# Causal mask added on VectorE per head, and two PSUM copies moved to ScalarE

## The diff under test

The mask matmuls are left out. VectorE runs one `tensor_tensor_reduce` per head instead of one reduction per unit: it adds the mask (in bf16, from SBUF) to the scores in PSUM, negates, writes the sum to a scratch tile, and delivers the minimum as the negated maximum. The copy of the transposed maxima and the copy of the values go to ScalarE. The value bias is folded, once at the start, through the output weights into the output bias. The values move to another PSUM bank and are formed one slot later, and some waits move with them.

```diff
 def pe_max(i, g, u):
     if u == 0:
         o = bk[:].rearrange("p (h k) -> p h k", h=HG)
-        nc.tensor.matmul(o, identb[:], maskneg[:], start=True, stop=False, skip_group_check=True)
         for h in range(HG):
-            m = nc.tensor.matmul(o[:, h], q[:, p0 + h, 0:P], k[:, p0 + h, 0:P],
-                                 start=False, stop=True, skip_group_check=True)
+            m = nc.tensor.matmul(o[:, h], q[:, p0 + h, 0:P], k[:, p0 + h, 0:P], start=True, stop=True)
     else:
         o = bk[:].rearrange("p (h k) -> p h k", h=2)
-        nc.tensor.matmul(o[:, :, P:T], identb[:], maskneg[:, 0:2], start=True, stop=False,
-                         skip_group_check=True)
         for h in range(2):
             hh = p0 + 2 * (u - 1) + h
-            m = nc.tensor.matmul(o[:, h], q[:, hh, P:T], k[:, hh, :],
-                                 start=False, stop=True, skip_group_check=True)
+            m = nc.tensor.matmul(o[:, h], q[:, hh, P:T], k[:, hh, :], start=True, stop=True)
...
 def dve_reduce(i, g, u):
...
-    nc.vector.tensor_reduce(o, s, AX.X, ALU.max, negate=True).then_inc(max_done, 1)
+    alone(dve)
+    heads, size = (HG, P) if u == 0 else (2, T)
+    mask = maskneg[:].rearrange("p j k -> p (j k)")[:, T - size:T]
+    for h in range(heads):
+        at = h if u == 0 else 2 * u - 2 + h
+        m = nc.vector.tensor_tensor_reduce(
+            out=masked[:, u, h * size:(h + 1) * size], in0=bk[:, h * size:(h + 1) * size], in1=mask, scale=-1.0,
+            scalar=-MASKED, op0=ALU.add, op1=ALU.min,
+            accum_out=negm[:, g % 2, 0 if u == 0 else 1, at:at + 1])
+    m.then_inc(max_done, 1)
...
-def dve_mT(i, g):
-    dve.wait_ge(maxT_ps, 4 * i.v + g + 1)
-    need(dve, row_dma[g % 2], rows_ready(i, g) - 16)
-    nc.vector.tensor_copy(mT[:, g % 2], mid_bank[0:2 * HG, 0:P].bitcast(BF16)).then_inc(mT_sb, 1)
+def act_mT(i, g):
+    act.wait_ge(maxT_ps, 4 * i.v + g + 1)
+    need(act, row_dma[g % 2], rows_ready(i, g) - 16)
+    nc.scalar.copy(mT[:, g % 2], mid_bank[0:2 * HG, 0:P].bitcast(BF16)).then_inc(mT_sb, 1)
...
-def dve_values(i):
-    dve.wait_ge(v_ps, i.v + 1)
-    need(dve, pv_ps, 4 * (i.v - 2) + 4)
-    for j in range(2):
-        m = nc.vector.tensor_tensor(vaug[:, i.par, j, :, 0:HD],
-                                    v_bank[:, j * P:(j + 1) * P].rearrange("p (h d) -> p h d", h=H),
-                                    bv_s[:, i.phase].rearrange("p (h d) -> p h d", h=H), ALU.add)
-    m.then_inc(v_sb, 1)
+def act_values(i):
+    act.wait_ge(v_ps, i.v + 1)
+    need(act, pv_ps, 4 * (i.v - 2) + 4)
+    if isinstance(i.v, int) and i.v == 0:
+        act.wait_ge(kstack_ok, 2)
+    nc.scalar.copy(vaug[:, i.par].rearrange("p j h c -> p (j h) c")[:, :, 0:HD],
+                   v_bank.rearrange("p (s d) -> p s d", d=HD)).then_inc(v_sb, 1)
+def pe_fold():                      # once, behind transposes of the value biases (bvT)
+    pe.wait_ge(fold_sb, 3)
+    for n in range(3):
+        m = nc.tensor.matmul(fold_bank[n], bvT[:, n], wo_s[:, n], start=True, stop=True)
+    m.then_inc(fold_ps, 1)
+def dve_fold():
+    dve.wait_ge(fold_ps, 2)
+    for n in range(3):
+        nc.vector.tensor_tensor(bo_s[:, n], fold_bank[n], bo_s[:, n], ALU.add).then_inc(bo_ok, 1)
...
 def pe_slot(step, k):
...
     if im:
+        if gm == 0:
+            pe.wait_ge(v_sb, im.v + 1)
+        if gm == 2 and nxt:
+            pe.wait_ge(v_sb, nxt.v + 1)
         pe_max_T(im, gm)
...
-    if k == 1 and nxt:
+    if k == 2 and nxt:
+        if im:
+            pe.wait_ge(mT_sb, 4 * im.v + gm + 1)
         pe_v(nxt)
 def act_slot(step, k):
+    if k == 3 and nxt:
+        act_values(nxt)
     if io:
         act_oT(io, go)
     if ie:
         act_exp(ie, ge, 0)
+    if im:
+        act_mT(im, gm)
 def dve_slot(step, k):
     if cur:
         dve_reduce(cur, k, 0)
-    if im:
-        dve_mT(im, gm)
...
-    if k == 2 and nxt:
-        dve_values(nxt)
```

More of the change, by code:

```diff
@@ L69, in build @@
         pv_bank, pre_bank, mid_bank, post_bank = bank[4:8]
-        v_bank, lg_bank = post_bank[:, 0:T], post_bank[:, T:T + 2 * E]
+        v_bank, lg_bank = mid_bank[:, T:2 * T], post_bank[:, T:T + 2 * E]
         rank_bank, sum_bank = post_bank[:, T + 4 * E:T + 6 * E], post_bank[:, T + 6 * E:T + 7 * E]
+        fold_bank = [pv_bank[:, n * P:(n + 1) * P] for n in range(3)]
         x_all = sb("x_all", [P, NT, P])
@@ L93, in build @@
         identb = sb("identb", [P, P], BF16)
-        maskneg = sb("maskneg", [P, HG, P], BF16)
+        maskneg = sb("maskneg", [P, 2, P], BF16)
+        masked = sb("masked", [P, 3, 2 * T], BF16)
         ones = sb("ones", [P, P])
@@ L127, in build @@
         hn = sb("hn", [P, 2, 2, P])
+        bvT = hn[:].rearrange("p a j d -> p (a j) d")
         hT = sb("hT", [P, 2, T])
@@ L185, in build @@
         qkf_sb, split, v_sb = sem("qkf_sb"), sem("split"), sem("v_sb")
+        fold_ps, fold_sb, bo_ok = sem("fold_ps"), sem("fold_sb"), sem("bo_ok")
         stack_dma = [sem("stack_dma0"), sem("stack_dma1")]
@@ L438, in pe_slot @@
             if k == 3 and old:
-                if nxt:
-                    pe.wait_ge(v_sb, nxt.v + 1)
                 if oldest and oldest.phase == 1:
@@ L463, in pe_slot @@
                 pe_o3(older)
-            if k == 1 and older and (nxt or oldest and oldest.phase == 1):
+            if k == 1 and older and oldest and oldest.phase == 1:
                 pe.wait_ge(res, NRES * older.v + 1)
@@ L505, in act_qk, with pe_fold_T, act_fold @@
                                      bias=bqk_s[:, i.phase, t:t + 1]).then_inc(qkf_sb, 1)
+        def act_values(i):
[5 more added lines that the diff above has]
+                           v_bank.rearrange("p (s d) -> p s d", d=HD)).then_inc(v_sb, 1)
+        def pe_fold_T():
+            pe.wait_ge(later_ld, LATER)
+            for n in range(3):
+                m = nc.tensor.transpose(fold_bank[n], bv_s[:, n], ident[:])
+            m.then_inc(fold_ps, 1)
+        def act_fold():
+            act.wait_ge(fold_ps, 1)
+            for n in range(3):
+                nc.scalar.copy(bvT[:, n], fold_bank[n]).then_inc(fold_sb, 1)
+        def pe_fold():
+            pe.wait_ge(fold_sb, 3)
+            for n in range(3):
+                m = nc.tensor.matmul(fold_bank[n], bvT[:, n], wo_s[:, n], start=True, stop=True)
+            m.then_inc(fold_ps, 1)
+        def dve_fold():
+            dve.wait_ge(fold_ps, 2)
+            for n in range(3):
+                nc.vector.tensor_tensor(bo_s[:, n], fold_bank[n], bo_s[:, n], ALU.add).then_inc(bo_ok, 1)
         def act_part(i):
@@ L513, in act_slot @@
             cur, nxt, nxt2, old, older = (item(step, d) for d in (0, 1, 2, -1, -2))
-            (ie, ge), (io, go) = group(step, k, 2), group(step, k, 4)
+            (ie, ge), (io, go), (im, gm) = group(step, k, 2), group(step, k, 4), group(step, k, 1)
+            if k == 3 and nxt:
+                act_values(nxt)
             if io:
@@ L776, in dve_slot @@
             cur, nxt, nxt2, old, older, oldest, first = (item(step, d) for d in (0, 1, 2, -1, -2, -3, -4))
-            im, gm = group(step, k, 1)
             ranked, placing = oldest and oldest.phase == 1, first and first.phase == 1
@@ L1477, in _ @@
                                     pattern=[[-1, P]], channel_multiplier=1).then_inc(const_ok, 1)
-            nc.gpsimd.affine_select(out=maskneg[:], in_=maskneg[:], compare_op=ALU.is_ge, fill=MASKED, base=0,
-                                    pattern=[[0, HG], [-1, P]], channel_multiplier=1).then_inc(const_ok, 1)
+            nc.gpsimd.affine_select(out=maskneg[:, 1], in_=maskneg[:, 1], compare_op=ALU.is_ge, fill=MASKED, base=0,
+                                    pattern=[[-1, P]], channel_multiplier=1).then_inc(const_ok, 1)
             pool.wait_ge(const_ok, 11)
@@ L1516, in loaded @@
                 act.wait_ge(later_ld, LATER)
+                act_fold()
                 first()
@@ L1548, in loaded, with nothing, folded @@
                 dve.wait_ge(later_ld, LATER)
-            run_steps(dve, behind(dve_slot, -1, [loaded]), *RUNS[0])
+            def nothing():
+                pass
+            def folded():
+                dve.wait_ge(bo_ok, 3)
+            run_steps(dve, behind(dve_slot, -1, [loaded, *[nothing] * 4, dve_fold, folded]), *RUNS[0])
             dve_tables()
@@ L1561, in _ @@
             pe.wait_ge(small_ld, SMALL)
-            run_steps(pe, behind(pe_slot, 0, [lambda: pe.wait_ge(later_ld, LATER)]), *RUNS[0])
+            run_steps(pe, behind(pe_slot, 0, [pe_fold_T, pe_fold, lambda: pe.wait_ge(bo_ok, 3)]), *RUNS[0])
             pe_jobs()
```

## The program it belongs to

```python
for l in range(L):                                   # after a first attention block without biases on q, k, v
    h = _ln(x, ln1_w[l], ln1_b[l])
    q, k, v = (h @ w[l] + b[l] for w, b in ((wq, bq), (wk, bk), (wv, bv)))   # 16 heads of 8
    att = jnp.einsum('bhqd,bhkd->bhqk', q, k) * hd ** (-0.5)
    att = jax.nn.softmax(jnp.where(causal, att, -jnp.inf), axis=-1)
    y = jnp.einsum('bhqk,bhkd->bhqd', att, v)
    x = x + y.reshape(B, T, C) @ wo[l] + bo[l]
    h = _ln(x, ln2_w[l], ln2_b[l])
    x = x + (_token_moe if l % 2 == 0 else _seq_moe)(h, ...)
```

## The kernel as it stood

| | before |
|---|---|
| median of 3 runs (lowest to highest) | 1293.72 us (1292.19 to 1295.46) |
| the profiled execution's own time / its span | 1296.67 us / 1295.0 us |
| TensorE matmul busy | 1063.0 us, 82% |
| VectorE busy | 966.4 us, 75% |
| ScalarE busy | 711.1 us, 55% |
| GpSimd busy | 663.9 us, 51% |
| mean granted clock of TensorE | 0.957 of full speed |

### Profiler output for the unedited kernel

The page is one execution under the profiler, slowest core; times in us unless marked ns, Lnnn a source line. Parts: engine busy times, 40 slices in busy tenths (PEclk is TensorE's granted clock), DMA queues, the critical chain, the costliest instruction groups (busy, mean ns, idle before and its releaser), DMA issues. The chain is left out here.

```text
span 1295.0 us, 36482 instructions
## 1 busy us (share of the span) xinstructions
PE 1063.0 (82%) x10163; PEld 786.2 (61%) x10258; DVE 966.4 (75%) x3059; ACT 711.1 (55%) x1502; POOL 663.9 (51%) x986
## 2 busy tenths in 40 slices
PE   1788888888899888888369999178788888868997
PEld 0565555556666565656269999145455555547996
DVE  3789999999989999899533333178888989855665
ACT  1466566666666656655145655145566566644564
POOL 3345555555555777776721111555666767422332
PEclk9999999999999999999679999589999999988999
DMA  5332111111111221121022222233312212100000
GB/s 148 99 92 68 50 49 34 41 49 51 52 45 40 63 65 49 54 62 43 33 87 70 72 69 70 66 104 101 86 42 64 63 40 62 51 2 5 20 19 22
DMA packets 120792, 74.56 MB, mean 58 GB/s; under 512 B 7936, under 2 KB 115712, under 8 KB 120704
## 3 DMA queue, kind: packets, MB, share of 16 engines
q1 hardware_dynamic: 101536, 54.48, 15.1%
q10 hardware_dynamic: 15072, 10.61, 2.9%
q0 software_dynamic: 4096, 8.40, 2.2%
HBM read 22.21 MB, written 12.71 MB: 27 GB/s over the span
## 5 line engine op out<-in xcount | busy, mean ns | idle before, releaser
L489 ACT ACTIVATE prob<-bank 128x512 f32<-128x512 f32 x576 | 341.5, 597 | 264.1 <-PE bank L319 151.5
L560 DVE TENSOR_REDUCE negm<-bank 128x2 f32<-128x512 f32 (+1 forms) x576 | 388.6, 678 | 53.0 <-PE bank L297 43.1
L861 POOL TENSOR_SCALAR_AFFINE_SELECT prob<-prob 128x512 f32<-128x512 f32 x384 | 248.7, 650 | 168.3 <-ACT prob L489 166.5
L338 PE MATMUL bank<-prob,vaug 128*32 128x256 f32 (+1 forms) x3072 | 165.9, 334 | 1.5 <-POOL prob L861 1.2
L305 PE MATMUL bank<-stack 126*128 126x256 bf16 x768 | 149.2, 275 | 0.0
L324 PE MATMUL bank<-stack 128*128 128x256 bf16 x768 | 147.8, 273 | 0.9 <-ACT prob L489 0.9
L1152 POOL COPY w_job<-w_s 128x512 f32 x72 | 47.1, 655 | 192.2 <-PE bank L1122 183.5
L1133 PEld LDWEIGHTS bank<-w_job,prob 128*128 128x128 f32 x1152 | 139.7, 192 | 3.6
L1133 PE MATMUL bank<-w_job,prob 128*128 128x128 f32 x1152 | 139.9, 275 | 0.0
L1144 ACT ACTIVATE prob<-bank,b_job 128x256 f32<-128x256 f32 x288 | 118.2, 469 | 16.1 <-PE bank L1122 14.6
L338 PEld LDWEIGHTS bank<-prob,vaug 128*32 128x32 f32 x3072 | 80.8, 109 | 75.7 <-issue 43.2
(11 more groups left out here) (174 smaller groups left out, 1971.6 us busy)
## 6 DMA issues: line engine op xcount, KB each, us to landing
stack<-parts SPq DMA_DIRECT2D x288, 128.0 KB
w_s<-e_w ACTq DMA_DIRECT2D x32, 256.0 KB, 2.9
oT<-x_routed SPq DMA_DIRECT2D x40, 128.0 KB, 2.1
y_routed<-oT SPq DMA_DIRECT2D x40, 128.0 KB, 1.8
stack<-mT SPq DMA_DIRECT2D x192, 4.0 KB
out<-x_all SPq DMA_DIRECT2D x16, 128.0 KB, 1.8
b_all<-e_b ACTq DMA_DIRECT2D x2, 512.0 KB, 8.3
x_routed<-hk,x_at POOLq DMA_INDIRECT x64, 2.3
```

Source lines behind the costliest of these rows:

```text
L338: m = nc.tensor.matmul(o, w, (prob0, prob1)[kb][:, g % 2, h], start=kb == 0, stop=kb == 1, skip_group_check=True)
L489: nc.scalar.activation(o, s, ACT.Exp, scale=SCALE).then_inc(exp_done, 1)
L560: nc.vector.tensor_reduce(o, s, AX.X, ALU.max, negate=True).then_inc(max_done, 1)
L861: nc.gpsimd.affine_select(out=t, in_=t, compare_op=ALU.is_ge, fill=0.0, base=0, pattern=[[0, HG], [1, P]], channel_multiplier=-1).then_inc ...
```

## Measured

New time over old: 1.0281, so slower.

The changed kernel took 1331.36 us (median; 1326.03 to 1333.43), the kernel before in the same rounds 1294.59 us: ratio 1.0281, 95% interval 1.0247 to 1.0314. It is 37 us slower.

The account below looks back on a forecast made before the run. VectorE was taken to set the pace in the attention stages, with TensorE close behind. +25 us of VectorE time less 45 us of idle time won back gave -20 us: 1275 us, range 1238 to 1330.

Parts of the forecast that it names:

- +25 us of VectorE time: VectorE, attention stages: fused operations added against reductions, maxima copy and value adds removed; some +25 us over 192 groups.
- -45 us of idle time won back: VectorE's waits for TensorE, 55 us: about 45 expected back, as TensorE loses 81 us of mask matmuls.
- The price of the fused operations: VectorE: steps of about 0.20 and 0.33 us, plus a guessed 0.02 for each of eight accumulators per group.
- ScalarE takes the copies into slack: ScalarE takes over the copies, some 0.45 us per group, with no time added to the sum.
- The strongest way to the other side: Fused operations on VectorE each 0.05 us dearer: +77 us against 45 to 50 won back, about 1322 us; slower 0.37.

## Review

### Why the prediction was wrong

The forecast was 1275 us, by +25 us of VectorE time and -45 us of idle time won back; the kernel took 1331 us, 37 us more than before the change.

**Main cause: VectorE's instruction stream, which the sum put at nothing.** The sum counted durations of operations only. The change makes 16 instructions out of 3 per group (eight operations, eight reads), and VectorE's loop bodies grew from 224 to 274 instructions to 329 to 380. In the second and third layer each jump back to the head of the loop then waits 3.1 us for issue, and from 460 to 590 us, while the second layer's loop runs, one instruction queue moves 14 packets, where it moved none between 470 and 580 us before the change. With those two loops written out and nothing else changed, the kernel took 1289.3 us, 42 us less. In the profiled executions, which lie 44 us apart, the two layers are 46.4 us shorter. The parts of that:

- The refill at the jump, 26.1 us. With the same bodies only moved within the program by semaphore increments ahead of the two layers, the stalls and the instruction packets in these loops vanished, and layers two and three took 26.1 us less. With the program moved by 48 instructions instead, the stalls left the third layer and came up in the first. So it is where a body lies that decides at these lengths: 329 instructions ran without a stall in one place and with one in another. The Trainium skill has the rule (Runtime: NRT & Kernel Launch, section "Instruction fetch mechanics"): "Branching breaks sequential prefetch", a jump whose target is outside the window of instructions held must fetch it first. The traces agree, at 3.1 us per jump.
- The rest, about 20 us by the layers' spans, is the loop form without a stall: the moved loops ran at 40.6 us per two items in both layers, against 37.8 and 39.7 written out. 96 semaphore increments per two items, put into the written-out second layer, cost that layer 30 us. That the loop's register instructions are the cause is supported by this, not shown by itself.

**The price of the fused operations was right in its steps.** The forecast took steps of about 0.20 and 0.33 us, and 0.02 more for delivering the accumulator. The steps were 0.21 and 0.345 us with it, 2.2 us per group against 2.28 forecast. VectorE's busy time rose by 17.8 us where 25 was forecast, but as the difference of two terms that were both too large: with the copies alone it fell by 27.2 us (61 forecast), and with both loops written out the fused operations added 60.8 us (86 forecast).

**The 45 us of idle time are the other step that failed.** The forecast had about 45 of the 55 us that VectorE waited for TensorE come back, because TensorE would be rid of 81 us of mask matmuls. Before the change VectorE waited 48.4 us for TensorE before its reductions (43.1 + 5.3). Even with the loops written out, it waited 49.8 us before the fused operations (40.9 + 2.2 + 6.7). In that kernel TensorE in turn waited 31.2 us for VectorE before the matmuls into the two banks, against 11.0 with mask matmuls and one reduction per unit. Reading a unit now takes VectorE four steps of 0.21 us or two of 0.345, where one step of 0.61 did. What came back is the idle time at the two copies, which left VectorE's queue (11.9 us before the value adds, 17.9 before the copy of the maxima). In the written-out form the fused operations cost 16.2 us against mask matmuls with one reduction (1289.3 against 1273.1), so this half of the change loses without any loop.

**That ScalarE takes the copies into slack was right, and it is the whole gain.** With the copies and the folded bias alone the kernel took 1274.1 us, 19.6 less than before. That is nearly the time forecast, from the other half of the change; that the two numbers meet is luck.

**The strongest way to the other side was put at 1322 us, near the time, for another reason:** it had each fused operation with its accumulator 0.05 us dearer than the rows say, and it was not.

The account: -19.6 (copies) + 16.2 (fused operations) + 42.0 (loop form), 38.6 us, less 1.0 that writing out brings to the copies alone, is 37.6; measured 37. These are differences between neighbouring kernels, so they add up by construction; what they show is the share of each.

### What to carry to other kernels

Before one instruction is cut into many on an engine that sets the pace, count that engine's instructions per loop turn, not only its busy time: look for idle time that ends on issue at the head of a turn, and for packets on an instruction queue while the loop runs. The packets of a whole execution are a weaker sign: written out, without a stall, this program still moved 70, against 45 before and 90 with the stalls. When two moves are in one change, price each alone; here one brought 20 us and the other took 57 in the looped program. A loop that stalls at its jump can be told from a slow operation by writing it out, or by moving it with idle instructions in a place where the engine waits.

### What was not expected of the hardware

- The stall at a loop's jump depends on where the body lies. 331 instructions stalled 3.1 us per jump, moved by 147 instructions they did not; 329 did not, moved by 48 they did.
- A semaphore increment on VectorE costs about 0.10 us when nothing hides it (67 in 6.76 us).
- The granted clock of TensorE fell, and not only with the stalls. In the middle of the third layer the mean was 1.00 before, all of it at 2.4 GHz, and 0.88 in the changed kernel, part of it at 1.2 GHz. In the first layer, where the program moved by 48 instructions stalls and the changed kernel doesn't, it was 0.94 against 1.00. But with the loops written out, without a stall, it was still 0.88 in the third layer, and with mask matmuls and reductions put back as well 0.98. What brought it down there was not tried, nor whether it is why the third layer gained less from the writing out (21.4 us) than the second (25.0).
